# A wait in the middle of each burst of eight indirect transfers on POOL

**Profiler page.** The page is one execution under the profiler, slowest core; times in us unless marked ns, Lnnn a source line. Parts: engine busy times, 40 slices in busy tenths (PEclk is TensorE's granted clock), DMA queues, the critical chain, the costliest instruction groups (busy, mean ns, idle before and its releaser), DMA issues.

```text
span 1156.8 us, 18759 instructions
## 1 busy us (share of the span) xinstructions
PE 905.8 (78%) x5866; PEld 635.8 (55%) x5875; DVE 721.4 (62%) x2334; ACT 586.5 (51%) x1131; POOL 404.4 (35%) x443
## 2 busy tenths in 40 slices
PE   0176568797767878899889899999899999896581
PEld 0176557675644655454454555445545478785571
DVE  7694253465364675656866864888787785664362
ACT  0023244765445547785646857656464665433240
POOL 1433444355456453413530500117002502226323
PEclk9987687998776999999989999999899999888796
DMA  9255455454413213100013100000000366456572
GB/s 333 63 160 176 141 164 160 141 172 127 126 30 96 74 56 101 53 14 21 6 34 86 44 8 23 16 1 1 1 1 1 101 195 194 137 167 191 158 232 59
DMA packets 129809, 111.76 MB, mean 97 GB/s; under 512 B 11144, under 2 KB 125456, under 8 KB 129392
## 3 DMA queue, kind: packets, MB, share of 16 engines
q1 hardware_dynamic: 119936, 90.49, 27.0%
q0 software_dynamic: 6144, 12.60, 3.7%
q10 hardware_dynamic: 3632, 7.48, 1.8%
HBM read 91.85 MB, written 21.70 MB: 98 GB/s over the span
## 4 chain that ended last, share of the span: by engine, by line
PE 52%; DVE 14%; ACT 8%; issue 6%; another core or an unknown queue 6%; POOL 6%; DMA 5%; SPq 3%; POOLq 0%; DVEq 0%; ACTq 0%
PE bank L705 12%; PE bank L1031 8%; PE bank L1054 5%; PE bank L641 5%; PE bank L753 5%; PE bank L648 2%; DMA att<-in_stage 2%; POOL x_slots L2654 2%; DMA x_group<-x_slots 2%; ACT L2167 2%; ACT att L2260 1%; PE bank L722 1%; PE bank L999 1%; DVE lsm L1790 1%
## 5 line engine op out<-in xcount | busy, mean ns | idle before, releaser
L705 PE MATMUL bank<-xt_group,w_gu 128*128 128x128 f32 (+1 forms) x1356 | 201.6, 298 | 36.8 <-ACT hid L2205 20.4
L705 PEld LDWEIGHTS bank<-xt_group,w_gu 128*128 128x128 f32 (+1 forms) x1356 | 182.4, 205 | 52.3 <-ACT hid L2205 21.0
L2167 ACT ACT_TABLE_LOAD x122 | 156.5, 1283 | 11.1 <-DVE negmax L1597 3.0
L1031 PE MATMUL bank<-picked,w_dyn 128*128 128x512 f32 x320 | 148.3, 614 | 0.0
L753 PE MATMUL bank<-w_dn,hid 128*128 128x128 f32 (+1 forms) x678 | 108.6, 296 | 23.8 <-issue 8.5
L753 PEld LDWEIGHTS bank<-w_dn,hid 128*128 128x128 f32 (+1 forms) x678 | 94.7, 208 | 31.6 <-issue 12.9
L2613 POOL TENSOR_SCALAR rstd<-mv 128x4 f32<-128x4 f32 x32 | 6.6, 206 | 288.7 <-DVE mv L1360 286.6
L1031 PEld LDWEIGHTS bank<-picked,w_dyn 128*128 128x128 f32 x320 | 60.4, 195 | 74.5 <-issue 73.1
L1556 DVE TENSOR_TENSOR hid<-bank,hid 128x256 f32<-128x256 f32 (+1 forms) x80 | 35.6, 453 | 93.6 <-ACT hid L2207 62.1
L2739 POOL TENSOR_TENSOR att<-att,lsm 128x512 f32<-128x512 f32 x64 | 67.7, 1076 | 57.1 <-DVE lsm L1790 50.8
L2672 POOL DMA_INDIRECT nx<-y_slots,pos x48 | 46.9, 978 | 114.9 <-DMA y_slots<-early 103.7
(11 more groups left out here) (343 smaller groups left out, 1848.1 us busy)
## 6 DMA issues: line engine op xcount, KB each, us to landing
w_gu<-in_ffn SPq DMA_DIRECT2D x53, 342.0 KB
w_gu<-in_ffn SPq DMA_DIRECT2D x60, 256.0 KB
x_group<-x_slots SPq DMA_DIRECT2D x57, 192.0 KB
y_slots<-early SPq DMA_DIRECT2D x57, 192.0 KB
w_dn<-in_ffn SPq DMA_DIRECT2D x53, 192.0 KB
w_dn<-in_ffn SPq DMA_DIRECT2D x60, 128.0 KB
w_gu<-in_ffn SPq DMA_DIRECT2D x60, 128.0 KB
w_dn<-in_ffn SPq DMA_DIRECT2D x60, 64.0 KB
```

The costliest lines, as they stand in the source:

```text
L705: last = nc.tensor.matmul(bk[0:rows, o:o + 128], w_gate_up(k, st, j, half, f), xt_group[:, group_slot(k, st, g), c:c + 128], start=True, s ...
L1031: last = nc.tensor.matmul(bk[:], part("dyn", "ex_w2")[:, h * 384 + at:h * 384 + at + 128], picked[:, 2 * h + t - 1, :], start=False, stop= ...
L2167: A.preload_act_table_set(name)
```

**Old kernel.**

| | us |
|---|---|
| median of three timed runs | 1148.18 |
| the three runs | 1142.58, 1148.18, 1154.79 |
| the profiled execution, its own time | 1158.6 |
| its span, first to last instruction | 1156.8 |
| mean granted clock of TensorE, share of full speed | 0.899 |
| TensorE busy | 905.8 |
| POOL busy | 404.4 |

**Reference program.**

```
x = _layernorm(x + _L0_attn_ref(x, ...), axis=-1)
x = _layernorm(x + _L0_ffn_ref(x, ...), axis=-1)
...
x = _layernorm(x + _L3_ffn_ref(x, ...), axis=-1)

def _L0_ffn_ref(...):
    routing_weights, selected = sparsemixer_eval(x @ router_w.T, JITTER_EPS)
    ...
    for e in range(E):
        h = jax.nn.silu(x @ w_gate[e].T) * (x @ w_up[e].T)
        out = out + dense_w[:, e:e + 1] * (h @ w_down[e].T)
```

**Change tried.** Before the fifth transfer of each burst (i == TILES) POOL waits until the stream's semaphore shows four landings of this burst: 128 for each earlier mixture, and 16 x 4 more. In the gather one burst is left out, that of the last stream's last mixture. All other instructions stay, in their order, on all engines.

```
@@ scatter(k, st)
                 for i in range(2 * TILES):
+                    if i == TILES:
+                        pool.wait_ge(T.scattered, 128 * list(MIX).index(st) + 16 * i)
                     G.indirect_dma_start(x_slots[n % 2][:], bass.IndirectOffsetOnAxis(ap=pos[:, s, i:i + 1], axis=0),
                                          src[:, s, i // 2, :], None).then_inc(T.scattered, 16)
                     if i % 2:
@@ gather(k, st)
                 for i in range(2 * TILES):
+                    if i == TILES and (k, st) != (STREAMS - 1, "H"):
+                        pool.wait_ge(T.gathered, 128 * list(MIX).index(st) + 16 * i)
                     dst = second(s, i // 2) if i % 2 else nx[:, s, i // 2, :]
                     G.indirect_dma_start(dst, None, y_slots[c][0:1 + 128 * n_blocks(c, st), :],
                                          bass.IndirectOffsetOnAxis(ap=pos[:, s, i:i + 1], axis=0)).then_inc(T.gathered, 16)
```

**Estimate beforehand.** It took TensorE (52% of the chain) as main bound, with POOL and an unknown entry 6% each. Stalls +12, returning cost +3, holds removed -27 gave -12 us: 1158.6 to 1147 profiled, 1136 timed; range 1120 to 1166 us.

**After the run.** Run time went down by 1.3%.

The changed kernel takes 1135.18 us, the median of 18 runs (1121.55 to 1141.53); the kernel before, timed beside it, 1148.26 us (18 runs, 1142.32 to 1154.79). The ratio is 0.9868, with a 95% interval of 0.9845 to 0.9892: 1.3% faster, some 15 us. The ratio leaves out three slow runs of the changed kernel, of 1139.84 to 1141.53 us; the two medians alone give 1.1%, 13 us. Its profiled execution has a span of 1127.4 us, 29.4 us less than the one before.

A forecast was written before the change was run, and what follows sets the result against it.

The forecast's parts named there:

- holds: Late releases between engines while indirect transfers are queued; eleven unknown pieces on the chain, 68.3 us.
- The wait is not met: At a burst's fifth transfer, due at 5.04 us, the fourth lands only at 6.0 to 6.3 us, so POOL stalls.
- The stall: POOL's lost time per wait: 1.8 us for a scatter, 2.1 us for a gather, taken as 2.0; 46 us over 23.
- Six places: Bursts at 44.9, 271.9, 288.7, 323.2, 423.1 and 911.2 us with a late follower: 6 x 2.0 = +12 us.
- a sign of being wrong: A wait by POOL in the chain outside the six places would show the prediction wrong.
- the cost that comes back: Where a hold covered POOL's lateness, the wait shows once the hold is gone: +3 us, ends 0 and 20.
- the first term: Stalls on the path at six bursts with a late follower: +12 us, bounds 7 and 46 us.
- 38 us to be had: Gain if holds vanished whole, TensorE being next bound: 30 to 45 us, taken as 38; 70% returned, 27 us.
- the eight stretches: Bursts from 83.9 to 1092.9 us, together 112.9 us, holding 66.3 of 68.3 us of pieces; TensorE busy 64.8 us.
- Holds stay: Rival: holds depend on traffic or the eight transfers, the wait only moves them; +12 to +17, 1163 us; chance 0.27.
- They go whole: Rival: the second half never queues enough to start a hold; -20 us, 1128 us; chance 0.18.
- Every wait on the path: Rival: all 23 waits of 2.0 us count, +46 us, 1194 us; chance 0.04.

The follow-up runs named there:

- e7_busy_mixtures: As e6_runs_of_four, but pauses only in the first and last mixture, without the bursts at 44.9 and 911.2 us, 13 pauses: 1115.08 us, ratio 0.9667.
- e6_runs_of_four: Kernel before plus an 8-column POOL power operation, no landing wait, after every fourth transfer in a row, whichever burst's; 24 pauses: 1122.10 us, ratio 0.9711.
- e11_half_pause: As e7_busy_mixtures, plus pauses in its remaining rows of eight or twelve (16 pauses), each a 4-column operation instead of 8: 1106.19 us, ratio 0.9654.
- e3_two_pairs: Kernel before, transfer pairs counted on two semaphores in turn; POOL waits only for the pair two back, at most four under way: 1149.90 us, ratio 1.0004.
- e13_half_rows: Kernel before with each scatter moving 64 of its 128 rows, gathers unchanged: 1150.48 us in a single run, beside 1146.68.

**Why the prediction was right.**

The forecast was 1136 us against 1135.18 measured, with the sign from the difference of two terms. The mechanism was right: holds shrink, stalls come, and the first is more. That the time is met to 1 us is luck: both sides came out larger than forecast, the holds by 6.5 us and the stalls on the chain by 4.4 us, and the runs of the changed kernel lie 20 us apart. Point by point:

- *The wait is not met, the change does what it says.* So for twenty of 23. The prediction excepted one burst; it missed the interleaved gathers of streams 0 and 1 in the last mixture. This was to be read from the order of POOL's steps before (pairs of two streams in turn), which the prediction did not look at for the gathers; it counted them as bursts of one stream, as the words on the kernel do.
- *The stall, 2.23 + 0.70 + 0.13 - 1.26 = 1.8 us.* The restart was mis-sized: 0.27 us after a landing that POOL already waits for, as in the chain above, not the 0.70 us read at a release by DVE in the earlier trace rows. On the other side landings are slower than the quiet rows: 2.22 us at 902, 2.69 at 261, 2.94 at 413 and 3.56 at 45.7 us. Nor is the transfer behind the wait 0.13 us longer: it takes 0.94 to 0.97 us at five of the six places (1.38 at 904.85 us). The stalls at the six are 1.2 to 2.6 us, and the twenty waits of 2.3 us, less the usual gap of 0.30, are 2.0 us on average: the size taken, by errors of opposite sign.
- *Six places, +12 us.* All six carry their stall on the chain of the changed kernel; from its rows it is 1.23 us at 902, 1.41 at 315, 1.60 at 279, 1.70 at 261, 1.95 at 413 and 2.56 at 45.7 us (landing plus 0.27 less 1.26), 10.5 in all. But five more stalls are on the chain, which the prediction itself had named as a sign of being wrong. They are 1.77 us at 141.69, 2.63 at 169.01, 1.85 at 343.92, 1.44 at 457.83 and 1.24 at 890.71 us, 8.9 in all. That POOL's next operation is released by something later in all other bursts does not hold there. Those at 141.69 and 890.71 us lie in bursts that had been held; they are the cost that comes back, 3.0 us where +3 was put. The other three, 5.9 us, are missing in the first term, which measures 16.4 us instead of 12. None of the six has a pause in e7_busy_mixtures, but no run shows their price in the time: its ratio is within the noise of e6_runs_of_four's.
- *38 us to be had, 70% of it returned.* The unknown pieces fell from 68.3 to 34.8 us (3.45, 4.95, 3.50 and the three in the rows without a pause), by 33.5 us where 27 was said. By the rows of this chain the sum is thus 16.4 + 3.0 - 33.5 = -14 us, beside -13 in the medians and -29.4 in the two traces. The prediction took TensorE's 64.8 us in the eight stretches as given; that the clock rises with less waiting, and the same matmuls take less time, was a term put at nothing. Of the 34.8 us 22.9 are the two rows without a pause. In bursts of the two mixtures that did get one, pieces of 0 to 3.5 us are left on the chain, which is the 0 to 3.4 us that the burst at 233.6 us had promised; a piece of 4.95 us at 593.35 us, in the second half of a split scatter outside them, is over it and was not foreseen. That 30 us and more were to be had is shown by e11_half_pause: 0.9654 is 40 us, the faster clock included.
- *What a hold is.* In the earlier trace rows ACT goes on at 132.87 and DVE at 133.39 us. By the 2.23 us of the earlier trace rows the transfer of 131.40 us lands at 133.6, so they do not go on "when it lands", as the prediction says, but 0.5 and 1.0 us after POOL has done with issuing it (131.40 + 0.97). And the matmul at 127.23 us has an idle time of 1.03 us "<-issue" before it: TensorE waited for no release that the trace shows and was late all the same. So late releases are not the whole of it.
- *Where holds are.* The prediction's eight stretches, and its remark that bursts between 320 and 900 us have no piece, go by the chain. Off it the trace of before has such waits there too: 10.38 us of ACT up to 431.85 us, in the burst of 423.1, and 7.20 us of DVE up to 609.52, behind that of 597.3. And the bursts of 44.9, 351.1, 719.9, 911.2 and 1134.7 us, eight in a row each, have no wait "<-remote" at all. So a row of eight can hold the others and need not; what decides it was not found.
- *The rivals.* Holds stay: refuted for a pause, true for e3_two_pairs, whose limit was hardly ever reached. They go whole: not in the changed kernel. Every wait on the path: no, eleven of the twenty stalls are on the chain.'s wait for y_slots, 103.7 us, which was to hide stalls of gathers, did so in part: 89.0 us of it are left.

The Trainium skill, page "DMA: Bandwidth & Descriptors", section "Rules for kernel authors", says to issue early and wait late. For the instructions of POOL alone the runs agree: a wait for the landing costs POOL 2.3 us on average. For the whole kernel they do not: with the waits it is 1.3% faster, since the back-to-back row costs the other engines more than the waits cost; that cost is on no row of POOL.

What is not settled is why other engines are late during such a row. It is not the number of transfers under way, not the bytes of other loads, not the rows of a transfer; a gap of 1.35 us on POOL is enough and 0.54 us is not. The number of DMA packets was the same in the kernel before and in the two runs with fewer bytes, so it was not tried. Which path they share was not found.

**What to carry to other kernels.**

Where a chain names a releaser that the program cannot have ("another core" on one core, "<-remote"), lay its pieces beside the bursts of the other engines: here all eleven lay in bursts of indirect transfers, and the cure was not on the engine that waited. Such a cure has two sides that must both be sized by place: 13 or 16 pauses where pieces stand gave 3.3 to 3.5%, 23 or 24 in nearly all bursts 2.1 and 2.9%, the 23 waits of the change 1.3%, 37 pauses none. Count the stalls on the chain of the changed kernel too, and not only those at the places that were named ahead. And a semaphore wait is a pause only where what it waits for was issued just before; in an interleaved order a plain pause counted in the issuing engine's own order is safer.

**What the runs showed of the hardware that was not expected.**

Eight or more indirect transfers in a row on POOL can delay the other engines, up to 12.2 us in one piece after the change (1049.43 us) and 18.8 us in e13_half_rows (1048.18 us), although POOL itself issues them at its usual 1.26 us and those that it waits for on the chain land in 2.2 to 3.6 us. Not every row of eight does. The delay does not depend on the bytes that other queues move (111.76 or 73.08 MB) or on rows per transfer (128 or 64). A small operation of POOL of 1.04 us after every fourth transfer, with 1.35 us between the transfers, is enough to take away nearly all of it where it stands (of e11_half_pause's pieces on the chain the longest, 6.70 us at 579.89 us, is in a burst without a pause). The fastest kernel tried, e11_half_pause, is 3.5% faster than the kernel before, by the counter above with `split` holding the bursts of the first and last mixture and pauses of 4 columns.
